# Grouping phase of a graph network kernel: relation weights waited for by pairs, the first five node tiles projected pair by pair, count product and sorting placed later

## The edit

The 16 weights of the first table signal eight semaphores, one for each pair, in place of one. The first node tile and the first four weights are loaded ahead of the constants and the edges, the other tiles and weights behind them. TensorE no longer begins with the count product and a wait for all weights: the units of the first five tiles run in the order of `order` (weights pair of units by pair of units, and for each all five tiles), from the sixth tile on tile by tile as before. The count product stands behind unit 15, and the helpers that stood at fixed tiles now stand at fixed unit numbers: first transpose from behind unit 4 to behind 22, parts from 24 to 42, places from 40 to 55 to 52 to 67, the other transposes from 52 to 58 to 64 to 70, and the sort steps from tiles 8 to 24 to tiles 10 to 24. The tiles' loads on the sync queue follow the new order.

```diff
-SORT_FROM = 8
+SORT_FROM = 10
 SORT_UNITS = (WINDOWS - SORT_FROM) * UNITS
+COUNTS_AT, TILE_WINDOWS_AT, PARTS_AT, PLACES_AT, LANES_AT = 15, 22, 42, 52, 64
...
-        w_in = sem("w_in")
+        w_in = [sem(f"w_in{i}") for i in range(UNITS)]
...
+        def load_w(sp, r):
+            sp.dma_start(w_f[:, :, r, :], d["L0_gnn_Wf"][r].rearrange("(k p) n -> p k n", p=P)).then_inc(w_in[r // 2], 16)
+
+        order = [(w, q) for pair in range(UNITS // 2) for w in range(GROUP) for q in (2 * pair, 2 * pair + 1)]
+        order += [(w, q) for w in range(GROUP, WINDOWS) for q in range(UNITS)]
+
         @block.sync
         def _(sp):
+            load_x(sp, 0)
+            for r in range(4):
+                load_w(sp, r)
             sp.dma_start(cst[:, :], d["consts"]).then_inc(loaded, 16)
...
-            for w in range(GROUP):
+            for w in range(1, GROUP):
                 load_x(sp, w)
-            for r in range(RELS):
-                sp.dma_start(w_f[:, :, r, :], d["L0_gnn_Wf"][r].rearrange("(k p) n -> p k n", p=P)).then_inc(w_in, 16)
+            for r in range(4, RELS):
+                load_w(sp, r)
...
-            def next_group(n):
-                for w in range(n * GROUP, (n + 1) * GROUP):
-                    sp.wait_ge(out_done, (w - GROUP + 1) * UNITS)
+            def next_tiles(first, end):
+                for w in range(first, end):
+                    sp.wait_ge(out_done, 1 + order.index((w - GROUP, UNITS - 1)))
                     load_x(sp, w)
 
-            next_group(1)
+            next_tiles(GROUP, SORT_FROM + 3)
...
+            next_tiles(SORT_FROM + 3, SORT_FROM + 5)
             sp.wait_ge(places_in, 16)
             sp.wait_ge(early_done, 1)
...
-            for n in (2, 3, 4):
-                next_group(n)
+            next_tiles(SORT_FROM + 5, WINDOWS)
...
-            pe.wait_ge(below_made, 1)
-            pe.matmul(rows_ps[:, 0:WINDOWS + 1], cst[0:EP, C_ONES:C_ONES + P], below[:, :],
-                      start=True, stop=True).then_inc(counts_done, 1)
-            pe.wait_ge(w_in, 16 * RELS)
-
-            def unit(w, q):
-                n = w * UNITS + q
+            def counts():
+                pe.wait_ge(below_made, 1)
+                pe.matmul(rows_ps[:, 0:WINDOWS + 1], cst[0:EP, C_ONES:C_ONES + P], below[:, :],
+                          start=True, stop=True).then_inc(counts_done, 1)
+
+            def unit(n, w, q):
+                if n < GROUP * UNITS:
+                    pe.wait_ge(w_in[q], 32)
                 if n >= 2:
                     pe.wait_ge(out_taken, n - 1)
...
-            for w in range(WINDOWS):
+            for at, (w, q) in enumerate(order):
                 pe.wait_ge(x_in[w % GROUP], 16 * (w // GROUP + 1))
-                for q in range(UNITS):
-                    unit(w, q)
-                    if w == 0 and q == 4:
-                        lanes(0, [win_t[:, 0, :]])
-                    if w == 3 and q == 0:
-                        parts()
-                    if w in (5, 6):
-                        for n in pieces_at((w - 5) * UNITS + q):
-                            places(n)
...
+                unit(at, w, q)
+                if at == COUNTS_AT:
+                    counts()
+                if at == TILE_WINDOWS_AT:
+                    lanes(0, [win_t[:, 0, :]])
+                if at == PARTS_AT:
+                    parts()
+                if PLACES_AT <= at < PLACES_AT + 2 * UNITS:
+                    for n in pieces_at(at - PLACES_AT):
+                        places(n)
+                if at == LANES_AT:
+                    lanes(1, [f_loc[:, q, :] for q in range(QUARTERS)])
...
+                if w >= SORT_FROM:
+                    step = (w - SORT_FROM) * UNITS + q
+                    for j in range(EJ * step // SORT_UNITS, EJ * (step + 1) // SORT_UNITS):
+                        sort(j)
```

More of the change, by code:

```diff
@@ L366, in sort @@
                     mm.then_inc(sort_done, 1)
-            for w in range(WINDOWS):
+            for at, (w, q) in enumerate(order):
                 pe.wait_ge(x_in[w % GROUP], 16 * (w // GROUP + 1))
-                for q in range(UNITS):
-                    unit(w, q)
-                    if w == 0 and q == 4:
-                        lanes(0, [win_t[:, 0, :]])
-                    if w == 3 and q == 0:
-                        parts()
-                    if w in (5, 6):
-                        for n in pieces_at((w - 5) * UNITS + q):
-                            places(n)
[L379 to L390, removed]
+                unit(at, w, q)
[10 more added lines that the diff above has]
+                    lanes(1, [f_loc[:, q, :] for q in range(QUARTERS)])
+                if at == LANES_AT + 2:
+                    lanes(2, [f_src[:, q, :] for q in range(QUARTERS)])
+                if at == LANES_AT + 4:
+                    lanes(3, [win_t[:, 1, :]])
+                if at == LANES_AT + 6:
+                    lanes(4, [f_idx[:, q, :] for q in range(QUARTERS)])
+                if w >= SORT_FROM:
+                    step = (w - SORT_FROM) * UNITS + q
+                    for j in range(EJ * step // SORT_UNITS, EJ * (step + 1) // SORT_UNITS):
+                        sort(j)
         @block.scalar
@@ L395, in _, with take @@
                 act.sem_inc(stored[st], 1)
-            def take(w, q):
-                n = w * UNITS + q
+            def take(n, w, q):
                 st = (n // 2) % STAGES
@@ L418, in take_places @@
                               place[:, n % 4, 0:m]).then_inc(places_out[n % 4], 16)
[L420 to L425, removed]
+            for at, (w, q) in enumerate(order):
+                take(at, w, q)
+                if PLACES_AT <= at < PLACES_AT + 2 * UNITS:
+                    for n in pieces_at(at - PLACES_AT):
+                        take_places(n)
             for st in range(STAGES):
```

## The computation

```python
def _typed_pass(feat, W, bias, src_idx, dst_idx, etypes, norm_per_edge, n):
    proj = jnp.einsum('ni,rio->rno', feat, W)
    m = proj[etypes, src_idx] + bias
    m = m * norm_per_edge[:, None]
    return segment_sum(m, dst_idx, num_segments=n)
m_forward = _typed_pass(feat, Wf, forward_bias, src, dst, etypes, norm_f, n)
m_backward = _typed_pass(feat, Wb, backward_bias, dst, src, etypes, norm_b, n)
return s + m_forward + m_backward
...
x = _layernorm(x + _L0_gnn_ref(x, ...), axis=-1)
```

## Where the time went without the edit

| | |
|---|---|
| time, median of 3 executions | 4814.5 us (4813.12 to 4814.65) |
| profiled execution, own time / span | 4820.46 us / 4818.7 us |
| TensorE matmul busy, whole span | 3294.4 us (68%) |
| VectorE busy, whole span | 3372.9 us (70%) |
| GpSimd busy, whole span | 2650.4 us (55%) |
| 0 to 25 us | TensorE 0.00 us busy, DMA share 0.78, 239 GB/s |
| 25 to 50 us | TensorE 13.95 us busy, DMA share 0.41, 138 GB/s |
| 50 to 75 us | TensorE 25.00 us busy, DMA share 0.51, 191 GB/s |
| 250 to 300 us | TensorE 50.00 us, VectorE 44.41 to 43.22 us busy, granted clock 1.00 |

### Its profile

The page is one execution under the profiler, slowest core; times in us unless marked ns, Lnnn a source line. Parts: engine busy times, 40 slices in busy tenths (PEclk is TensorE's granted clock), DMA queues, the critical chain, the costliest instruction groups (busy, mean ns, idle before and its releaser), DMA issues. The chain is left out here.

```text
span 4818.7 us, 60913 instructions
## 1 busy us (share of the span) xinstructions
PE 3294.4 (68%) x12590; PEld 1945.4 (40%) x12590; DVE 3372.9 (70%) x8429; ACT 857.5 (18%) x1843; POOL 2650.4 (55%) x2683
## 2 busy tenths in 40 slices
PE   7999899997666647676767735655555655456664
PEld 2444455554444434444444423333333332233332
DVE  6588766666555547777787747877667777477777
ACT  2222100002666542122121300000100000300001
POOL 4000177776777727453533167775177774377772
PEclk9999999998888877787888867877777777677777
DMA  5322366666666655343534265665266664466664
GB/s 181 143 99 96 121 205 202 201 197 187 199 196 197 185 137 163 109 141 99 142 103 102 82 182 174 195 185 145 91 183 173 190 190 110 134 176 193 191 177 111
DMA packets 414647, 757.28 MB, mean 157 GB/s; under 512 B 81954, under 2 KB 232805, under 8 KB 414217
## 3 DMA queue, kind: packets, MB, share of 16 engines
q0 software_dynamic: 127872, 354.77, 28.1%
q1 hardware_dynamic: 271860, 346.53, 21.9%
q10 hardware_dynamic: 14610, 52.65, 2.7%
HBM read 576.61 MB, written 177.01 MB: 156 GB/s over the span
## 5 line engine op out<-in xcount | busy, mean ns | idle before, releaser
L709 POOL DMA_INDIRECT rows<-dram_nodes,src_idx x1760 | 1695.0, 963 | 1138.3 <-issue 501.8
L1718 PE MATMUL att_sum_ps<-rows,att_onehot 128*128 128x265 f32 (+1 forms) x3520 | 1172.7, 459 | 55.4 <-ACT rows L1760 31.6
L1928 DVE TENSOR_TENSOR acc<-acc,att_sum_ps 128x265 f32 (+1 forms) x1760 | 748.6, 425 | 169.9 <-PE att_sum_ps L1718 130.5
L884 POOL DMA_INDIRECT fwd_rows<-dram_rel_table_f,fwd_idx x440 | 433.3, 985 | 598.3 <-ACTq L746 464.6
L1913 DVE TENSOR_TENSOR rows<-rows,att_weight_ps 128x256 f32<-128x256 f32 x1760 | 718.8, 415 | 13.2 <-ACT att_weight_ps L1758 12.4
L1718 PEld LDWEIGHTS att_sum_ps<-rows,att_onehot 128*128 128x128 f32 x3520 | 600.1, 209 | 315.6 <-DVE rows L1913 119.5
L884 POOL DMA_INDIRECT bwd_rows<-dram_rel_table_b,bwd_idx x440 | 417.5, 949 | 148.7 <-issue 125.5
L934 PE MATMUL bwd_sum_ps<-bwd_rows,bwd_onehot 128*128 128x257 f32 x880 | 297.8, 495 | 189.2 <-DMA bwd_rows<-dram_rel_table_b,bwd_idx 161.7
L1613 PE MATMUL att_sum_ps<-att_nt_part,att_hot_t 128*128 x1320 | 238.5, 186 | 248.7 <-DVE rows L1913 122.9
L323 PE MATMUL group_out_ps<-group_w_f,rel_xt 128*128 128x512 f32 x800 | 373.3, 598 | 0.0
L907 PE MATMUL fwd_out_ps<-w_b,rel_xt 128*128 128x512 f32 x800 | 363.1, 597 | 14.4 <-DVE fwd_rows L989 14.4
(11 more groups left out here) (288 smaller groups left out, 4117.5 us busy)
## 6 DMA issues: line engine op xcount, KB each, us to landing
att_onehot<-dram_hot SPq DMA_DIRECT2D x440, 256.0 KB
att_hot_t<-dram_hot_t SPq DMA_DIRECT2D x440, 128.0 KB
dram_rel_table_f<-rel_stage ACTq DMA_DIRECT2D x100, 512.0 KB, 2.6
dram_rel_table_b<-rel_stage SPq DMA_DIRECT2D x100, 512.0 KB
dram_hot<-bwd_hot SPq DMA_DIRECT2D x110, 256.0 KB
rows<-dram_nodes,src_idx POOLq DMA_INDIRECT x1760, 3.3
dram_hot_t<-bwd_hot_t SPq DMA_DIRECT2D x110, 128.0 KB
dram_nodes<-nt SPq DMA_DIRECT2D x20, 660.0 KB
```

What stands on the lines that cost most here:

```text
L709: gp.indirect_dma_start(out=rows[:, k % 2, t * STEP + j, 0:width], out_offset=None, in_=table, in_offset=bass.IndirectOffsetOnAxis(ap=idx[ ...
L884: gp.indirect_dma_start(out=rows[:, at * STEP + j, 0:FEAT], out_offset=None, in_=table, in_offset=bass.IndirectOffsetOnAxis(ap=idx[:, tile ...
L1718: pe.matmul(sum_ps[j][:, 0:width], onehot[:, t % RING, j, :], rows[:, half, t * STEP + j, 0:width], start=True, stop=True).then_inc(sum_ma ...
L1928: v.tensor_tensor(a, a, sum_ps[j][:, 0:width], ALU.add).then_inc(sum_taken, 1)
```

## Forecast, written ahead of the run

TensorE was taken to bound the grouping phase; 29.5 - 3.5 - 1.5 - 1.5 = 23 us gained before the next phase, so 4814.5 - 23 = 4791.5, say 4792 us, between 4782 and 4808.

## Timing with the edit

Change in run time: -0.37%.

| | before | changed |
|---|---|---|
| time, median of 5 executions each | 4814.5 us (4809.94 to 4820.48) | 4792.97 us (4790.07 to 4806.39) |
| profiled execution, span | 4818.7 us | 4804.6 us |
| TensorE's first product | 36.05 us | 5.29 us |
| last product of the sort | 565.88 us | 548.96 us |
| first gather of the next phase | 573.62 us | 557.04 us |

The ratio of the times is 0.9963, with a 95% interval of 0.9949 to 0.9978: 10.6 to 24.6 us faster. By its middle value the change is thus faster by more than 0.2% of the time, and the grouping phase itself is shorter by 16.6 to 16.9 us in the profiled executions. The changed kernel's profiled execution was the slowest of its five (4806.39 us). Its part behind the grouping phase took 2.8 us more than that of the kernel before; in which part the other four executions were shorter isn't known, as they left no trace.

A forecast was written before the change was run, and what follows sets the result against it.

The forecast's parts named there:

- TensorE as the bound, also in a denser sort: Grouping phase: TensorE bounds it; VectorE waits 43.4 us for it while sorting, so has room for slightly denser sort steps.
- First unit at 6.5 us, 29.5 us earlier: Start of grouping: the first unit needs only one tile and two weights, so TensorE starts at 6.5 us, 29.5 us earlier.
- 2.5 us for a slow start: First sixteen units: 2.5 us added to 16 x 1.72 us, giving 30 us, so TensorE reaches the count product at 36.5 us.
- 3.5 us of waiting at the count product: Count product: edges land some 4 us later, counts are ready near 40 us, TensorE arrives at 36.5 us; 3.5 us given back.
- 1.5 us for late node tiles: Start of grouping: node tiles that land late cost TensorE 1.5 us, added to the other losses.
- Stores as a burden on the loads only: Ranks' totals before the parts: 4 us later from the queue, some 3 us more from stores competing with loads; 1.5 us lost.
- 6.5 us in the forecast: All given back from the early start: 3.5 us at the count product, 1.5 us for the totals, 1.5 us for late tiles.

## Afterwards

### Why the forecast of about 23 us less came out right: the early start, with one term missed and some luck in the time

The main cause is the earlier start of TensorE, which bounds the grouping phase. In the kernel before its first product came at 36.05 us and the last of the sort at 565.88 us; in the changed one they came at 5.29 and 548.96 us. With only the start held back in the changed kernel (count product and all weights first) the last product came at 570.26 us and the time was 4815.13 us, 1.0002 of the kernel before (0.9992 to 1.0013). From first to last product that took 529.75 us, before 529.83 us: the new order and the new places of the count product, helpers and sort steps are worth nothing without the early start.

- **TensorE as the bound, also in a denser sort.** Right. VectorE waited 24.5 us for TensorE's sort products, before 43.4 us; it never became the limit.
- **First unit at 6.5 us, 29.5 us earlier.** Right: 5.29 us, 30.8 us earlier. The 2.5 us for a slow start were 2.0 us: the first copy came 9.01 - 5.29 = 3.7 us behind the first product, and a unit takes 1.72.
- **3.5 us of waiting at the count product, because the counts come near 40 us.** The step held: the counts are ready 4.4 us later than before (40.46 against 36.05 us), as the edges now land at 14.14 us and not at 9.72. The wait itself was 0.8 us, because TensorE had already lost its time ahead of it.
- **1.5 us for late node tiles.** The forecast added these to the 3.5 us, but a TensorE that waits for the counts anyway loses nothing by stalls ahead of them, so one of the two had to shorten the other. The tiles' own cost was put too small. TensorE waited 3.8 us for tile 1, and then ran slow: the granted clock was 0.50 from 16 to 19 us, and the third unit's copy started 17.20 - 10.73 = 6.5 us behind the second's, the fourth's 2.7 us behind the third's, where 1.72 each would do. Together that is 5.7 us. Up to the count product the sum is still close, as it ran at 40.46 us and the forecast had it near 40.
- **Stores as a burden on the loads only.** This is the step that missed. The forecast let the stores delay the window marks (the loads from which VectorE ranks the edges), by some 3 us, and through them the parts, for 1.5 us. The marks landed 10 us later, 7.2 us of it by the early stores: with TensorE held back at the start they landed at 58.31 us in place of 65.54 us. But the larger effect ran the other way. The marks' loads delayed the stores, ScalarE waited 3.8, 3.7, 5.5 and 2.9 us for stage buffers, and TensorE with it. With the loads of the marks held back until 36 units were done a store landed after 2.9 us in place of 17.1 us, and the same 11 units took 19.6 us in place of 28.5: 8.9 us, for which the forecast had nothing. Of these about 1.7 us are an estimate for TensorE's clock, which was granted 0.50 from 57 to 59 us after 2.9 us of standing (four products in 3.43 us by the trace, where 4 x 0.43 would do). At the parts VectorE then waited 5.0 us for TensorE, so the 1.5 us there was zero.

What was given back is thus about 5.7 + 8.9 = 14.6 us, against 6.5 us in the forecast. From start and end it is 30.8 - 16.9 = 13.9 us; the kernel before had a slower second unit (its copy at 42.79 us, 2.5 us behind the first and not 1.72), which is about the difference. The phase ended 16.9 us earlier and the next one began 16.6 us earlier, not 23. That the forecast time of 4792 us lay so near the measured 4792.97 us was luck, since the kernel scatters more than the missing 6 us: 21 executions of the kernel before took 4806.86 to 4821.98 us. The rest of the kernel, whose code didn't change, shows it in the traces: from the last sort product to the end it took 4252.8 us before, 4255.6 us in the changed kernel, 4253.3 with the start held back, 4240.0 with the first five tiles projected one after the other and 4248.3 with tiles 1 to 4 loaded ahead of the edges. That a median of five came out 21.5 us lower is within 10.6 to 24.6 us and is no evidence for 23 rather than 16.6. What makes that part scatter was not tested.

How much of the 14.6 us is to be had is limited by VectorE's chain. The count product's weight load still waited 0.8 us for the counts, so with the counts as they are nothing is to be had ahead of it. Behind it, in the changed kernel the totals were made at 91.08 us, and TensorE reached the parts at 96.24 us, so removing all its stalls ahead of that point, with the chain as it is, would move it by about 96.24 - 91.4 = 4.8 us. The 4.8 us is an estimate from these rows. With node tiles 1 to 4 loaded ahead of the edges the first stall was gone and the sort ended at 549.00 against 548.96 us; but the edges landed 2.3 us and the marks 4.7 us later in that kernel, and ScalarE waited 8.3 us less for stores, so it doesn't show the worth of the stall alone.

The order by pairs is a smaller part: with the five tiles one after the other, and all else as in the changed kernel, TensorE waited 7.2 us ahead of the third unit and the sort ended at 555.64 us, 6.7 us later. So about 10 of the 16.9 us come already without it. The time of that kernel, 4793.51 us, doesn't show the 6.7 us.

### What to carry to other kernels

When the engine that bounds a phase starts earlier, add up its own work from first to last instruction (529.8 us here) and then look for each of its inputs that does not move with it; stalls ahead of a wait for a late input don't add to it. With the wait for the node tile removed, the wait at the count product grew from under 1 us to 7.4 us. Transfers that used to run while the engine was idle now run against its stores, so look for waits in both directions, the load that lands late and the output buffer that isn't freed. Where the unchanged rest differs by up to 15.6 us between traces, judge a change of 17 us by the end of its own phase in the trace, beside the time.

### What was not expected of the hardware

- **Stores waited while the DMA engines were half idle on average.** From 41 to 67 us ScalarE waited up to 5.5 us for one 512 KB store, and the median store took 17.1 us to land, in a stretch in which the mean DMA share was 0.58; with the marks out of that stretch the share was 0.52, the stores took 2.9 us, and none was waited for. The windows of the changed kernel and of the one with late marks (stretch, length, busy us of PE, PEld, DVE, ACT, POOL, granted clock, DMA share, GB/s):

```profile
5.30:8.80 3.50, 3.50 (x4) 1.46 (x5) 0.00 (x0) 0.00 (x0) 0.00 (x0) 1.00 0.89 268
16.00:19.00 3.00, 3.00 (x5) 1.35 (x4) 2.79 (x7) 0.59 (x1) 0.00 (x0) 0.50 1.05 335
41.00:67.00 26.00, 19.68 (x42) 7.50 (x40) 8.29 (x35) 5.14 (x11) 15.37 (x15) 0.93 0.58 208
57.00:59.00 2.00, 1.99 (x3) 0.97 (x4) 0.00 (x0) 0.35 (x1) 1.70 (x2) 0.50 0.71 246
```
```profile
41.00:67.00 26.00, 26.00 (x63) 11.65 (x64) 6.91 (x34) 8.62 (x15) 14.93 (x15) 1.00 0.52 172
```

  Each load of marks writes 5 partitions, 103.8 KB. The Trainium skill, page "DMA: Bandwidth & Descriptors", section "Why a DMA increments its semaphore by 16 and not by 1", says that such a transfer is spread over the largest number of engines up to 16 that divides the slowest dimension of both sides, and takes the lowest-numbered ones; by that rule these loads would run on 5 engines, and a store spread over 16 would wait for those 5. The mean share of 0.58 beside the 17.1 us can be read that way; the share of single engines isn't shown by these traces, so the mechanism stays argued, while the cause (the marks' loads) is shown.

- **A short wait for a tile cost more than the wait.** After TensorE had been idle for 3.8 us, the granted clock was 0.50 (1.2 GHz) from 16 to 19 us, as the second row above shows, and 1.00 (2.4 GHz) again from 19 us on; the weight loads of the unit came 0.85 us apart instead of 0.43. The same came back at 57 us, after 2.9 us idle (the fourth row). The Trainium skill, page "TensorE: Matmul & The Clock Gate", section "HAM oscillation — how this bites in real kernels", describes waits for transfers that throttle the engine again; the trace agrees, with about 5.7 - 3.8 = 1.9 us for the first of these waits. The granted clock doesn't tell all: from 5.3 to 8.8 us the first row has 1.00, yet the weight loads came 0.86 us apart (6.27, 7.13 and 7.99 us), about as from 16 to 19 us.
